# Input transposes moved from TensorE to VectorE block transposes, with the blocks placed by DMA

**Profiler page.** The page is one execution under the profiler, slowest core; times in us unless marked ns, Lnnn a source line. Parts: engine busy times, 40 slices in busy tenths (PEclk is TensorE's granted clock), DMA queues, the critical chain, the costliest instruction groups (busy, mean ns, idle before and its releaser), DMA issues.

```text
span 249.0 us, 4807 instructions
## 1 busy us (share of the span) xinstructions
PE 241.9 (97%) x1594; PEld 217.8 (87%) x1594; DVE 169.3 (68%) x376; ACT 126.8 (51%) x226; POOL 117.1 (47%) x132
## 2 busy tenths in 40 slices
PE   7899989999999999999999999999999999999994
PEld 6789877899888988899888988899888998899884
DVE  3689997677684966777684966767684974457353
ACT  2576476645437534645446534546356444644460
POOL 2622794673067704574067613475057622565250
PEclk9999999999999999999999999999999999999999
DMA  7963450000200010000200001000200002000202
GB/s 224 345 200 106 149 170 1 1 3 1 84 3 0 1 65 21 0 0 0 84 0 0 0 33 51 0 0 0 84 0 0 0 3 81 0 3 0 84 3 84
DMA packets 11307, 11.75 MB, mean 47 GB/s; under 512 B 416, under 2 KB 11040, under 8 KB 11296
## 3 DMA queue, kind: packets, MB, share of 16 engines
q1 hardware_dynamic: 10480, 10.81, 13.5%
q10 hardware_dynamic: 816, 0.79, 0.9%
HBM read 7.41 MB, written 4.19 MB: 47 GB/s over the span
## 4 chain that ended last, share of the span: by engine, by line
PE 89%; DVE 4%; DMA 2%; ACT 1%; issue 1%; POOL 1%; SPq 0%; POOLq 0%
PE up L364 33%; PE a_bank L294 33%; PE d_bank L387 16%; PE a_bank L285 4%; DMA wat<-in_L_attn_w_attn_dram 2%; PE d_bank L410 2%; DVE z_lo L687 1%; DVE above L778 1%; DVE below L778 1%; ACT x2T_hi L523 1%; POOL rstd L859 1%; DVE x2T_lo L687 1%; ACT w12T L576 0%; PE up L285 0%; PE d_bank L402 0%
## 5 line engine op out<-in xcount | busy, mean ns | idle before, releaser
L874 POOL TENSOR_TENSOR hid_lo<-hid,hid_hi 128x512 fp32r<-128x512 f32 x39 | 50.9, 1305 | 95.0 <-ACT hid_hi L562 95.0
L364 PE MATMUL up<-x2T_hi,w12T 128*128 128x512 f32 x176 | 69.7, 396 | 0.8 <-ACT w12T L576 0.6
L364 PE MATMUL up<-x2T_lo,w12T 128*128 128x512 f32 x176 | 69.6, 396 | 0.0
L739 DVE TENSOR_TENSOR hid<-up,gate 128x512 f32<-128x512 f32 (+1 forms) x48 | 33.0, 687 | 45.7 <-ACT gate L553 45.4
L562 ACT ACTIVATE hid_hi<-hid 128x512 fp32r<-128x512 f32 x40 | 25.2, 630 | 31.5 <-DVE hid L739 31.5
L387 PE MATMUL d_bank<-w3T,hid_hi 128*128 128x256 f32 x160 | 40.7, 291 | 0.0
L364 PEld LDWEIGHTS up<-x2T_hi,w12T 128*128 128x128 f32 x176 | 33.1, 188 | 8.0 <-ACT w12T L576 0.8
L364 PEld LDWEIGHTS up<-x2T_lo,w12T 128*128 128x128 f32 x176 | 33.0, 188 | 7.0
L387 PE MATMUL d_bank<-w3T,hid_lo 128*128 128x256 f32 x160 | 39.1, 281 | 0.0
L553 ACT ACTIVATE gate<-up 128x512 f32<-128x512 f32 x40 | 23.5, 587 | 19.7 <-PE up L364 19.6
L681 DVE TENSOR_SCALAR xn<-xs,mv,rstd 128x256 f32 (+1 forms) x64 | 29.2, 507 | 2.1 <-POOL rstd L859 1.3
(11 more groups left out here) (126 smaller groups left out, 513.9 us busy)
## 6 DMA issues: line engine op xcount, KB each, us to landing
xs<-in_L_attn_x_dram SPq DMA_DIRECT2D x7, 512.0 KB, 4.2
out_dram<-xs SPq DMA_DIRECT2D x7, 512.0 KB, 2.9
w_n<-in_L_ffn_w_dram SPq DMA_DIRECT2D x2, 640.0 KB, 5.9
w_n<-in_L_ffn_w_dram SPq DMA_DIRECT2D x1, 704.0 KB, 8.1
wat<-in_L_attn_w_attn_dram SPq DMA_DIRECT2D x1, 512.0 KB, 5.7
out_dram<-xs SPq DMA_DIRECT2D x2, 256.0 KB, 2.2
xs<-in_L_attn_x_dram ACTq DMA_DIRECT2D x1, 256.0 KB, 3.6
xs<-in_L_attn_x_dram SPq DMA_DIRECT2D x1, 256.0 KB, 3.2
```

Of the source, the lines that this page charges most:

```text
L364: last = pe.matmul(up_bank[n % 2][g][:, :], w12T[:, k, c, :], part[:, k, :], start=(at == 0), stop=(at == 2 * KD - 1))
L739: dve.tensor_tensor(hid[rows, n % 2, :], up_bank[n % 2][1 if n < HC else 0][rows, :], gate[rows, n % 2, :], ALU.mult).then_inc(hid_ready, 1)
L874: pool.tensor_tensor(o, i, h.bitcast(F32), ALU.subtract).then_inc(hid_lo_ready, 1)
```

**Old kernel.**

- time, median of 3 runs: 251.09 us (250.84 to 252.65)
- span of the profiled execution: 249.0 us
- TensorE busy: 241.9 us, 97% of the span
- VectorE busy: 169.3 us, 68%
- ScalarE busy: 126.8 us, 51%
- GpSimd busy: 117.1 us, 47%
- TensorE share of the chain that ended last: 89%
- TensorE transposes (L285): 128 in all, 8 for each of two norms of 8 batches
- DMA, mean over the span: 47 GB/s

**Task.**

```python
x = x + attn(layernorm(x), w_attn, w_o)      # windows of 128 tokens, each with the one before it
x = x + ffn(layernorm(x), w1, w2, w3)        # 256 -> 704 -> 256, weights rounded to -1, 0, 1

# attn
q, k, v = jnp.split(x @ w_attn.T, 3, axis=-1)
sim = jnp.einsum('bwie,bwje->bwij', bq / W, bk2)
attn = jnp.square(jax.nn.relu(jnp.where(keep, sim, 0.0)))
out = jnp.einsum('bwij,bwje->bwie', attn, bv2) @ w_o.T

# ffn
hidden = sigmoid(x @ q(w1).T) * (x @ q(w2).T)
out = hidden @ q(w3).T
```

**Change tried.** The input transposes of batches 2 to 7 leave TensorE. VectorE turns all 32 x 32 blocks of `xn1` in one instruction behind the normalisation. The sync queue writes the result to a DRAM scratch in four DMAs (32 partitions each), which puts the blocks in their places, and reads it back in one DMA as `xT_raw`. ScalarE and VectorE make `xT_hi` and `xT_lo` from `xT_raw` in SBUF with a reordering of the columns, where they read a PSUM bank before. Batches 0 and 1, and all transposes of `xn2`, stay as they were.

```diff
--- before.py
+++ after.py
@@ -36,9 +36,6 @@
 
 
 ZT, UV, SC, YA, XT, X2T = range(6)
-A_USES = 12
-
-
 FIRST_TURNS = {(0, XT): 0, (0, ZT): 2, (0, UV): 4, (1, XT): 6, (0, SC): 8, (1, ZT): 10, (0, YA): 12, (1, UV): 14,
                (0, X2T): 16}
 FIRST_HIGHS = {(0, XT): 0, (0, ZT): 2, (0, UV): 4, (1, XT): 6, (1, ZT): 8, (1, UV): 10, (0, X2T): 12}
@@ -48,22 +45,14 @@
 
     if isinstance(b, int) and (b, stage) in FIRST_TURNS:
         return FIRST_TURNS[b, stage]
-    if stage == XT:
-        return b * A_USES - 2
-    if stage == X2T:
-        return b * A_USES + (10 if isinstance(b, int) and b == last else 12)
-    return b * A_USES + 2 + 2 * stage
+    return b * 10 + {ZT: 4, UV: 6, SC: 8, YA: 10, X2T: 12}[stage]
 
 
 def highs_of(b, stage, last):
 
     if isinstance(b, int) and (b, stage) in FIRST_HIGHS:
         return FIRST_HIGHS[b, stage]
-    if stage == XT:
-        return b * 8 - 2
-    if stage == X2T:
-        return b * 8 + (6 if isinstance(b, int) and b == last else 8)
-    return b * 8 + 2 + 2 * stage
+    return b * 6 + {ZT: 4, UV: 6, X2T: 8}[stage]
 
 
 def build(nc, x, w_attn, w_o, w1, w2, w3, out):
@@ -82,6 +71,8 @@
 
     x_dram = x.rearrange("b (j p) d -> p b j d", p=P)
     out_dram = out.rearrange("b (j p) d -> p b j d", p=P)
+
+    bounced = nc.dram_tensor("bounced", [D, T], F32, kind="Internal").ap()
 
     with ExitStack() as ctx:
         def sb(name, shape, dt=F32):
@@ -122,6 +113,8 @@
         veps1, veps2 = sb("veps1", [P, NB]), sb("veps2", [P, NB])
         rstd1, rstd2 = sb("rstd1", [P, NB]), sb("rstd2", [P, NB])
         xn1, xn2 = sb("xn1", [P, NB, D]), sb("xn2", [P, NB, D])
+        turned = sb("turned", [P, NB * D])
+        xT_raw = sb("xT_raw", [P, KD, T])
         xT_hi, xT_lo = sb("xT_hi", [P, KD, T], F32R), sb("xT_lo", [P, KD, T], F32R)
         x2T_hi, x2T_lo = sb("x2T_hi", [P, KD, T], F32R), sb("x2T_lo", [P, KD, T], F32R)
         z_hi, z_lo = sb("z_hi", [P, KD, T], F32R), sb("z_lo", [P, KD, T], F32R)
@@ -166,6 +159,9 @@
         hid_hi_ready, hid_lo_ready, hid_lo_last = sem("hid_hi_ready"), sem("hid_lo_ready"), sem("hid_lo_last")
         d_full, out_ready = sem("d_full"), sem("out_ready")
         stored = sem("stored")
+        turned_ready, xT_landed = sem("turned_ready"), sem("xT_landed")
+        bounce_written = sem("bounce_written")
+        x_hi_ready, x_lo_ready = sem("x_hi_ready"), sem("x_lo_ready")
         waits_alone = sem("waits_alone")
 
         block = ctx.enter_context(nc.Block())
@@ -239,12 +235,31 @@
                 dst = xs[:, bass.ds(i * XB, XB)].rearrange("p (j d) -> p j d", j=NB)
                 src = x_dram[:, bass.ds(i, 1)].rearrange("p o j d -> p (o j) d")
                 sp.dma_start(dst, src).then_inc(x_loaded, 16)
-            with sp.Fori(0, B - 1) as i:
-
-                sp.wait_ge(out_ready, 2 * i + 2)
-                dst = out_dram[:, bass.ds(i, 1)].rearrange("p o j d -> p (o j) d")
-                src = xs[:, bass.ds(i * XB, XB)].rearrange("p (j d) -> p j d", j=NB)
+
+            def store(b):
+                sp.wait_ge(out_ready, 2 * b + 2)
+                dst = out_dram[:, bass.ds(b, 1)].rearrange("p o j d -> p (o j) d")
+                src = xs[:, bass.ds(b * XB, XB)].rearrange("p (j d) -> p j d", j=NB)
                 sp.dma_start(dst, src).then_inc(stored, 16)
+
+            def place(b):
+
+                sp.wait_ge(turned_ready, b - 1)
+                for q in range(4):
+                    sp.dma_start(bounced.rearrange("(g c) (q e) -> q c g e", c=32, e=P)[q],
+                                 turned[32 * q:32 * q + 32, :].rearrange("c (g e) -> c g e", e=P)).then_inc(bounce_written, 16)
+                sp.wait_ge(bounce_written, (b - 1) * 64)
+                if not isinstance(b, int):
+
+                    sp.wait_ge(x_lo_ready, (b - 2) * KD)
+                sp.dma_start(xT_raw[:, :, :], bounced.rearrange("(k p) t -> p k t", p=P)).then_inc(xT_landed, 16)
+
+            place(2)
+            store(0)
+            with sp.Fori(2, B - 1) as i:
+                place(i + 1)
+                store(i - 1)
+            store(B - 2)
 
             for h in range(2):
                 sp.wait_ge(out_ready, 2 * B - 1 + h)
@@ -298,8 +313,11 @@
             def z_products(b):
 
                 x_hi, x_lo = xT_of(b)
+                if not (isinstance(b, int) and b < 2):
+
+                    pe.wait_ge(x_lo_ready, (b - 1) * KD)
                 for m in range(KD):
-                    bk = a_take(b, ZT, m, need=XT)
+                    bk = a_take(b, ZT, m, need=XT if isinstance(b, int) and b < 2 else None)
                     ms = slice(m * P, (m + 1) * P)
                     three(bk[:, :], [(m_hi[:, k, ms], m_lo[:, k, ms], x_hi[:, k, :], x_lo[:, k, :])
                                      for k in range(KD)]).then_inc(a_full, 1)
@@ -482,8 +500,6 @@
                     pe.wait_ge(prep_drained, N_FILLS)
                 down(f, 0)
                 up(f, 5)
-                if ahead:
-                    turn(a + 1, XT, xn1, xn1_ready)
                 down(f, 1)
                 down(f, 2)
                 down(f, 3)
@@ -524,6 +540,14 @@
 
             def x_high(b):
                 high_pair(b, XT, lambda k: xT_of(b)[0][:, k, :])
+
+            def x_high_landed(b):
+
+                act.wait_ge(xT_landed, (b - 1) * 16)
+                for k in range(KD):
+                    act.activation(xT_hi[:, k, :].rearrange("p (j q r) -> p j q r", j=NB, q=4),
+                                   xT_raw[:, k, :].rearrange("p (q j r) -> p j q r", j=NB, q=4), ACT.Copy)\
+                       .then_inc(x_hi_ready, 1)
 
             def z_high(b):
                 high_pair(b, ZT, lambda m: z_hi[:, m, :])
@@ -642,7 +666,7 @@
                     hid_high(f, n)
                 gates(f, 5)
                 if ahead:
-                    x_high(a + 1)
+                    x_high_landed(a + 1)
                 hid_high(f, 5)
                 tail_stack(f)
                 x2_high(a)
@@ -689,6 +713,24 @@
             def x_low(b):
                 for k in range(KD):
                     low(b, XT, k, xT_of(b)[0][:, k, :], xT_of(b)[1][:, k, :])
+
+            def turn_blocks(b):
+
+                wait_alone(dve, xn1_ready, (b + 1) * NB)
+                if not isinstance(b, int):
+
+                    dve.wait_ge(xT_landed, (b - 2) * 16)
+                dve.transpose(turned[:, :].rearrange("p (g j r) -> p g j r", j=NB, r=32),
+                              xn1[:, :, :].rearrange("p j (g c) -> p g j c", c=32)).then_inc(turned_ready, 1)
+
+            def x_low_landed(b):
+
+                for k in range(KD):
+                    dve.wait_ge(x_hi_ready, (b - 2) * KD + k + 1)
+                    dve.tensor_tensor(xT_lo[:, k, :].rearrange("p (j q r) -> p j q r", j=NB, q=4),
+                                      xT_raw[:, k, :].rearrange("p (q j r) -> p j q r", j=NB, q=4),
+                                      xT_hi[:, k, :].rearrange("p (j q r) -> p j q r", j=NB, q=4).bitcast(F32),
+                                      ALU.subtract).then_inc(x_lo_ready, 1)
 
             def z_low(b, chunks=range(KD)):
                 for m in chunks:
@@ -819,6 +861,7 @@
                 hidden(f, 1)
                 if ahead:
                     normalise(a + 1, mv1, rstd1, rstd1_ready, a + 3, xn1, xn1_ready)
+                    turn_blocks(a + 1)
                 hidden(f, 2)
                 mask(a, 0)
                 mask(a, 1)
@@ -829,7 +872,7 @@
                 hidden(f, 5)
                 normalise(a, mv2, rstd2, rstd2_ready, a * 2 + 2, xn2, xn2_ready, (2, 3))
                 if ahead:
-                    x_low(a + 1)
+                    x_low_landed(a + 1)
                 x2_low(a)
                 add_ffn(f)
```

**Predicted.** TensorE, busy for 97% of the span, was taken as the bound. Per step minus 0.88, plus 0.75, plus 0.4 gave 0.3 us, over six steps nearly 2 us more: 253.0 us, between 248.0 and 258.5.

**Outcome.** New time over old: 1.036, so slower.

The changed kernel takes 260.2 us (median of 4 runs, 259.6 to 261.25). Against the runs of the kernel before (median 250.97 us) the ratio is 1.036, with a 95% interval of 1.031 to 1.040: about 9 us slower.

What follows compares the result with a forecast made beforehand.

Steps and rivals of the forecast that it cites:

- TensorE's saving: TensorE, six loop steps: eight transposes fewer in each give back 0.88 us a step, 5.3 us in all.
- The delay through VectorE's queue: VectorE, ahead of hidden 2 and masks: 1.2 us delay; TensorE's attention 0.75 us late, second norm waits about 0.4 more.
- the placing by DMA hides, narrowly: DMA placing of transposed blocks: four-part write and read back take 8 to 9 us, landing about 141, before ScalarE needs them.
- a transpose at half rate: VectorE's block transpose: at half rate it costs another 1.1 us a step, giving 259 us.

**Why the prediction was wrong.**

The time came out 9.2 us above the kernel before, where about 2 us were forecast (253.0 us, at most 258.5). The main cause of the loss is that the change costs each of its six steps 2.37 us in two places and saves TensorE only 0.82 us: 1.30 us because the block transpose delays VectorE's queue, and 1.07 us because VectorE's subtraction for `xT_lo`, now with two SBUF operands, holds up GpSimd's subtraction on the tail of the hidden layer. The prediction saw the first and missed the second. That the kernel would get slower rather than faster it had for the right reason; with the second cost taken away the kernel took 254.86 us, near the forecast.

- **TensorE's saving was right.** Forecast 0.88 us a step. With both costs taken away (the block transpose moved behind the masks, `xT_lo` read from PSUM) the step shrank from 28.29 to 27.47 us, by 0.82 us, and the kernel took 248.05 us.
- **The delay through VectorE's queue was right in mechanism and a little small.** Forecast was a delay of 1.2 us (transpose 1.1, wait 0.1) that costs TensorE 0.75 us at the attention and 0.4 us at the second norm, 1.15 us in all. Measured: the transpose took 1.25 us and the wait ahead of it 0.23 us; `at_lo` came 1.44 us late, the attention 0.81 us. At the second norm TensorE lost less, about 0.24 us, counted from the gap between the starts of its two groups of transposes (1.15 us, 0.91 before), and some 0.25 us went in small pieces elsewhere. The whole delay cost 1.30 us a step: the step took 28.77 us with the transpose ahead of the masks and 27.47 us with it behind them, both with `xT_lo` read from PSUM.
- **The step that failed: everything about the placed blocks was put at nothing.** The prediction says "the placing by DMA hides, narrowly" and has no term for what the readers of the placed blocks do to other engines. The placing did hide: 7.5 us from the transpose to the landing, against 8 to 9 forecast. But placing into SBUF changes what VectorE reads. The subtraction that makes `xT_lo` took a PSUM bank and an SBUF tile, and now takes two SBUF tiles. It runs no longer for that, 1.28 us for the pair, so its own row shows nothing; the price stands in GpSimd's row. GpSimd's subtraction on the tail, which starts 0.07 us behind it, took 2.34 us instead of 1.29, and TensorE waited 0.92 us for it ahead of the last products of the step. With that one operand read from PSUM and all else left as changed, the operation took 1.28 us, the step 1.07 us less, and the kernel 254.86 us instead of 260.2. With the operand moved to SBUF in the kernel before, the operation took 2.35 us without any DMA placing.
- **Why it was not free, when it was free in the kernel before.** With the operand in SBUF and nothing else changed in the kernel before, the longer operation ended at 145.25 and TensorE came to the tail at 145.44. The kernel before had 1.25 us of slack there (end at 143.95, use at 145.20), so 1.05 us more fitted in. With the change GpSimd starts the operation 1.43 us later against the step (16.36 us behind the `hid` product ahead of the normalisation, 14.93 before), because of the transpose, while TensorE comes hardly later, and the slack is gone: with `xT_lo` read from PSUM in the changed kernel the short operation ended at 148.39 and its result was used at 148.52, the same 0.13 us that the handing over takes where TensorE waits (152.34 to 152.47). With the transpose moved behind the masks and `xT_lo` read from PSUM, the slack goes another way: GpSimd ends nearly where it did (16.36 us behind that `hid` product, 16.22 before), but TensorE, relieved of its transposes, arrives 16.60 us behind it instead of 17.47. So the saving itself eats the slack, and two SBUF operands cost 28.37 - 27.47 = 0.90 us a step even there, against 1.07 us with the transpose ahead of the masks.
- **The range.** Its upper side was set by one fear, a transpose at half rate, priced at 259 us and so even above the 258.5 us of the range. That did not come: the transpose took 1.25 us, against 1.1 us forecast and 2.2 us at half rate. A cost of the same size came from a place that had no term.

How the collision works can be read from all six kernels. In the three in which VectorE reads two SBUF tiles, GpSimd's operation ends at a fixed time behind the end of VectorE's pair, whether it started 0.07 or 0.32 us behind VectorE: 152.34 - 151.21 = 1.13 us in the changed kernel, 145.25 - 144.11 = 1.14 us with SBUF operands in the kernel before, 144.97 - 143.85 = 1.12 us with the transpose moved. That is nearly the operation's own 1.28 us, as if GpSimd had begun only when VectorE was done. In the three with one operand in PSUM the two run side by side at full speed. The Trainium skill, page "SBUF — State Buffer", section "SBUF: two separate sides", says that VectorE and GpSimd share a pair of ports as an exclusive lock and not as a split of bandwidth, and that a VectorE operation with two SBUF inputs takes it against a GpSimd operation that reads SBUF. By that rule GpSimd stands still for as long as VectorE's instruction lasts, and the trace agrees, here for both instructions of the pair: 1.05 us lost out of 1.21 us of overlap, and none with PSUM. The same section states that DMA and engine accesses to SBUF do not slow each other; the runs here agree in so far as the long GpSimd operation came without the placing DMA, and the short one with it.

**What to carry to other kernels.**

When a result moves from PSUM to SBUF, look at who reads it: a VectorE operation whose second tensor operand is now in SBUF may be no slower itself and still stop GpSimd beside it, so the cost is to be looked for in GpSimd's rows. In a kernel whose critical engine is busy for 97%, ask of every instruction added to another engine what stands behind it in the queue and how much slack each of those has; here 0.82 us of relief was outweighed by a 1.25 us instruction put ahead of the masks, and the same instruction 1.8 us of queue later cost nothing at the attention. Two small delays can share one piece of slack: check them together, not one by one. And the time that the busiest engine wins is taken from the slack of everything that it waits for: with the transpose moved out of the way, TensorE arrived 0.87 us sooner at an operation that had had 1.25 us to spare, and a stretch that the kernel before would have hidden cost 0.90 us a step.

**What the runs showed of the hardware.**

- Two SBUF operands in a VectorE subtraction of 128x512 f32 (0.68 us each, two in a row) held GpSimd's subtraction of 64x512 f32 up by 1.05 us, from 1.29 to 2.34 us, and were themselves no slower than with one operand in PSUM.
- VectorE's transpose of all 32 x 32 blocks of a 128x1024 f32 tile took 1.245 us in each of the 6 of the changed kernel, with a permuted block order on its output. The Trainium skill, page "VectorE: DVE Perf Modes", section "The three transpose paths", says that it yields separately transposed 32 x 32 blocks and not a full 128 x 128 transpose; this kernel is built on that, with five DMAs behind each such instruction to put the blocks in their places, and no run leaves them out.
- Four DMA writes of 128 KB to DRAM in pieces of 512 bytes, issued one behind the other in 1.85 us, and a read of 512 KB back took 7.5 us in all, from the end of the transpose; the writes landed 2.5 us after their issue, the read 3.5 us.
